# A MetaFormer layer with a pooled-expert end on one core: wide down products, the last unit's rows turned on PE, and attention's sum in two tiles

## The chip, the cores and the metric

One of the eight cores of a Trainium2 chip. The metric is device microseconds of one execution; the runs before have a median of 1470.79 us (three runs, 1468.45 to 1473.43).

## What is computed

The input has four images of 128 channels and 128 x 128 positions. Two halves of the work follow each other:

```
x = x + conv(ln_c(x)) + conv(transposed)       # per token: three layer norms,
                                               # att = W_out(silu(y1)), t += att,
                                               # t += sigmoid(recep) * value(relu(key)^2)
t  = tokens of x;  z = ln(t)                   # 16384 tokens per image
p  = softmax over tokens of (gate_w z + gate_b)     # 64 experts
topv, topi = top 8 tokens of each expert
pooled = sum_k topv[k] * z[topi[k]]            # one row per image and expert
out = W2(gelu(W1 pooled + b1)) + b2            # 128 -> 512 -> 128, an expert's own W1, W2
t[topi[k]] += topv[k] * out                    # scatter add
```

The first half is dense; the second picks rows, so it can end only when the last token's logits are known.

## The kernel before, in words

The tokens come in `UNITS` = 64 units of 1024 (two images side by side, 512 tokens of each); pair q = 0 is units 0 to 31, q = 1 units 32 to 63. The program is written as one software pipeline: every engine has a function `step(i)` that is called for i = -4 to 65 (`run_steps`, L248), the steps 5 to 56 in two hardware loops that are unrolled four times, the others written out. In step i an engine works on several units at once, by letter: i itself (key, value and recep products), e = i+1, f = i+2, a = i+3 and d = i+4 (the earlier stages of units that follow), b = i-1 (the residual sum that ends a unit, x1) and c = i-2 (the gate logits). The order of work on an engine is the order in which its `step` is written; engines meet by semaphores alone.

What the change touches of a step:

- **DVE** (L634): z2 = second norm of unit e (L623), x1 of unit b (L648) and its statistics, statistics of d and a, z3 = last norm of b (L623), silu, the 32 x 32 transpose of z3 into `z3_cut` (L680), the maximum of c's logits (L684), rk (L692), attention's sum t1 of f (L699) and its statistics (L617), the index scan of c's maxima (L703), z0 of d (L709). t1 is one tile: before L699 DVE waits for `res_ready` of unit f-1 (L696), that is, for POOL to have read the tile.
- **POOL** (L374): two wide operations on t0 of unit a (L380, L383), the rstd of four norms (L355 to L362, where L359 is the power), res = t1 + x of unit e (L394), and copies of c's eight maxima and indices (L407, L408).
- **PE** (L913): rows are turned by `turn_all` (L883), and z2 of e waits for x1 of b, since both use the PSUM tile `misc`.
- **The way of a unit's z3 to the gate product:** after DVE's transpose, SP writes the blocks to DRAM in four pieces (L293) and reads them back turned into `tn` (L297); PE multiplies them with the gate weights (L948), ACT adds the bias (L523). DVE waits for the logits of c before it transposes z3 of b (L676), in every step.

After the last step, q = 1: `find` and `locate` (L729, L742) get the eight row numbers of each expert, `gather` (L432) fetches the rows by eight indirect DMAs on POOL's queue (L440), `picked_stats`, `picked_ln` and `pool_picked` norm and pool them (L771, L443, L779), PE turns the pooled rows, and the experts begin. They go in 16 lots of four: `up` (L1001; 512 columns per expert, the four experts in four column groups), ACT's copy (L590), `turn_up` (L1012), DVE adds the bias (L835), ACT's gelu (L601), `down` (L1024). `down` makes, for each of the four experts, four products of 128 columns that are summed over the chunks f in PSUM. Between, DVE makes the shares of the scatter (`add_share`, L818). After all lots the results are copied, turned, given their bias, turned back (L840 to L853, L1044 to L1054), multiplied with the shares (L1061), added to the rows (L857) and scattered (L458). The weights of a lot are 2 MB in two halves (up, down), in a ring of seven (`RING`): lots 0 to 2 have their own tiles and are loaded at the start, lots 3 to 6 lie in tiles of the dense half, and lots 7 to 15 take the place of lots that are done (L334 to L345).

Of the kernel before, what the change touches and what calls it, by code (L numbers as in the profile page):

```python
# [14 lines left out]
P = 128  # L15
# [37 lines left out]
UNROLL = 4  # L53
Z1_FIRST = 4
# [6 lines left out]
def metaformer_kernel(nc, x, cst, wff, outs):  # L61
    ctx = ExitStack()
    with ctx:
# [29 lines left out]
        t1 = sb("t1_tok", [P, GROUPS, P])  # L93
# [63 lines left out]
        shift = sb("pool_shift", [P, 2])  # L157
# [3 lines left out]
        hact = sb("expert_hidden", [P, 2, FC * FG * BATCH])  # L161
# [8 lines left out]
        part = t1[:, :, :].rearrange("p g c -> p (g c)")  # L170
        up_sb = z1[:, :, :].rearrange("p (a g) c -> p a (g c)", a=2)
        down_sb = [z1, t1]
# [35 lines left out]
        z3_parked = sem("z3_parked")  # L208
        z3_blocked, tn_loaded = sem("z3_blocked"), [sem("tn_loaded0"), sem("tn_loaded1")]
# [59 lines left out]
        def _(sp):  # L269
# [8 lines left out]
            def step(i):  # L278
# [41 lines left out]
            run_steps(sp, step, {0: load_first, UNITS: load_hidden})  # L320
# [31 lines left out]
        def ln_on_pool(s, base, stat, var, neg_mu, shift, rs, n):  # L352

            tt = nc.gpsimd.tensor_tensor
            tt(out=var, in0=stat[:, :, 2], in1=eps_sum[:, n, :], op=ALU.add).then_inc(s, 1)  # L355
# [3 lines left out]
            tt(out=rs, in0=var, in1=g_half[:, :], op=ALU.pow).then_inc(s, 1)  # L359
# [5 lines left out]
        def _(pool):  # L365
# [8 lines left out]
            def step(i):  # L374
# [15 lines left out]
                if real(e):  # L390
# [3 lines left out]
                    nc.gpsimd.tensor_tensor(out=res[:, e[0] % 2, :, :], in0=t1[:, :, :], in1=xt[:, e[0] % 4, :, :],  # L394
# [37 lines left out]
            def gather(q):  # L432
# [3 lines left out]
                pool.wait_ge(rows_ready, q + 1)  # L436

                pool.wait_ge(res_ready, UNITS - 2)
                for k in range(TOPK):
                    nc.gpsimd.indirect_dma_start(out=picked[:, q * TOPK + k, :], out_offset=None, in_=rows_of(q),  # L440
                                                 in_offset=row_index(q, k)).then_inc(gathered[k], 16)

            def picked_ln(q):  # L443
                pool.wait_ge(g_stats_ready, q + 1)
                ln_on_pool(g_ln, lambda k: pool.wait_ge(g_ln, q * LN_STEPS[3] + k), g_st[q][:, :, :],
                           g_va[:, q, :], None, None, g_rstd[:, q, :], 3)
# [3 lines left out]
            picked_ln(1)  # L450

# [653 lines left out]
```

## Time and profile before

| | |
|---|---|
| median of three runs | 1470.79 us |
| the profiled execution, device time | 1469.61 us |
| its span in the profile | 1467.8 us |
| mean granted TensorE clock | 0.976 |
| busy PE, DVE, POOL, ACT | 92%, 86%, 80%, 78% of the span |

The page's 40 slices show PE at nine tenths or more from slice 3 to 34 and at full clock there, then a hole of two to three slices (PE at 1 to 6 tenths, clock 5 to 7 tenths, about 1320 to 1375 us), a full stretch while the DMA engines are at 6 to 7 tenths, and an end in which PE is nearly idle. Shares of busy time are averages over these stages; each is read for itself.

### The profile page before, as it was taken

Reading aid. Unit: us, or ns where it says so; the run is one execution under the profiler, and the core shown is the slowest. Engines: PE = TensorE matmul, PEld = TensorE weight load, DVE = VectorE, ACT = ScalarE, POOL = GpSimd, SP = SyncE. Lnnn points to the kernel's source line nnn. Section 1 sums busy time; section 2 is a strip of 40 time slices with the busy share of each in tenths; the row PEclk is TensorE's granted clock in tenths of the full one; section 3 lists DMA queues with packets and bytes.
Section 4 is the critical chain, followed back from the end, with each engine's and each line's share of the span. In section 5 each row is a group of like instructions: output and inputs, shape, how many; then the busy total and the mean of one; then the engine's idle time right before and its main releaser. Section 6 shows DMA issues by size and latency. Waiting matters only on the chain.

```text
span 1467.8 us, 23218 instructions
## 1 busy us (share of the span) xinstructions
PE 1354.2 (92%) x6552; PEld 885.6 (60%) x6552; DVE 1262.3 (86%) x2688; ACT 1144.8 (78%) x1651; POOL 1178.7 (80%) x1012
## 2 busy tenths in 40 slices
PE   3889999999999999999999999999999999991692
PEld 2656666666666666666666666666666666650362
DVE  4699999999999999999999999999999999876551
ACT  3679888889888888888888988888988888861220
POOL 6788889988888998888998888998888899633204
PEclk9999999999999999999999999999999999995797
DMA  2163323233333233332323332323333223227670
GB/s 86 34 239 116 115 94 106 89 113 114 114 100 100 92 108 114 114 110 90 101 100 115 114 114 96 100 89 114 114 114 100 100 93 118 77 91 256 258 329 29
DMA packets 70332, 171.49 MB, mean 117 GB/s; under 512 B 8208, under 2 KB 40976, under 8 KB 66064
## 3 DMA queue, kind: packets, MB, share of 16 engines
q1 hardware_dynamic: 69264, 168.85, 33.5%
q0 software_dynamic: 1024, 2.10, 0.5%
q8 instruction: 21, 0.34, 0.1%
q14 instruction: 23, 0.19, 0.0%
HBM read 102.76 MB, written 68.16 MB: 116 GB/s over the span
## 4 chain that ended last, share of the span: by engine, by line
PE 75%; DVE 16%; POOL 3%; issue 3%; DMA 1%; ACT 1%; SPq 0%; DVEq 0%; POOLq 0%
PE kv L908 24%; PE key L893 18%; PE misc L883 11%; PE misc L967 8%; PE misc L893 6%; PE misc L948 5%; DVE work L709 4%; DVE work L623 3%; DVE stats L617 3%; DVE t_tok L699 2%; DVE unit_index L703 1%; DVE x_tok L648 1%; PE key L1031 1%; PE misc L1031 1%; PE kv L1007 1%
## 5 line engine op out<-in xcount | busy, mean ns | idle before, releaser
L908 PE MATMUL kv<-hidden,constants 128*128 128x512 f32 x1024 | 498.0, 599 | 2.1 <-ACT hidden L475 2.1
L359 POOL TENSOR_TENSOR rstd<-var,minus_half 128x8 f32<-128x8 f32 x256 | 425.5, 1662 | 15.0
L470 ACT ACTIVATE hidden<-key,bias_key_recep 128x1024 f32<-128x1024 f32 x256 | 282.9, 1105 | 66.9 <-PE key L893 65.0
L908 PEld LDWEIGHTS kv<-hidden,constants 128*128 128x128 f32 x1024 | 180.3, 189 | 166.3 <-issue 113.5
L475 ACT ACTIVATE hidden<-hidden 128x1024 f32<-128x1024 f32 x256 | 271.2, 1059 | 8.1
L380 POOL TENSOR_TENSOR work<-work,g_b_twice 128x1024 f32<-128x1024 f32 x64 | 202.3, 3162 | 33.4 <-DVE work L709 33.3
L893 PE MATMUL key<-y_chan_hi,w_key_recep_hi 128*128 128x512 f32 x512 | 218.5, 427 | 0.0
L479 ACT ACTIVATE z_tok<-t_tok,shift,rstd 128x128 f32<-128x128 f32 x512 | 208.9, 479 | 7.5 <-POOL shift L362 7.5
L893 PE MATMUL key<-y_chan_lo,w_key_recep_hi 128*128 128x512 f32 x512 | 201.5, 394 | 0.0
L893 PE MATMUL key<-y_chan_hi,w_key_recep_lo 128*128 128x512 f32 x512 | 200.3, 391 | 0.0
L355 POOL TENSOR_TENSOR var<-stats,eps_of_sums 128x8 f32<-128x8 f32 x256 | 110.0, 430 | 111.0 <-DVE stats L617 106.6
L617 DVE BATCH_NORM_STATS2 stats<-x_tok 128x6 f32<-128x256 f32 x512 | 183.4, 420 | 2.0 <-DMA x_tok<-x_dram 2.0
L617 DVE BATCH_NORM_STATS2 stats<-t_tok 128x6 f32<-128x256 f32 x512 | 181.2, 417 | 4.2 <-POOL t_tok L383 4.2
L883 PEld LDWEIGHTS misc<-ident,work 128*128 128x128 f32 x1024 | 114.4, 141 | 112.4 <-DVE work L623 56.4
L883 PE MATMUL misc<-ident,work 128*128 128x128 f32 x1024 | 142.6, 279 | 20.5 <-DVE work L623 7.9
L383 POOL TENSOR_TENSOR t_tok<-work,g_b_twice 128x1024 f32<-128x1024 f32 x64 | 155.1, 2423 | 5.0
L394 POOL TENSOR_TENSOR residual_tok<-t_tok,x_tok 128x1024 f32<-128x1024 f32 x64 | 151.9, 2374 | 0.0
L699 DVE TENSOR_TENSOR t_tok<-t_tok,misc 128x512 f32<-128x512 f32 x128 | 82.6, 684 | 71.6 <-PE misc L967 41.1
L709 DVE TENSOR_SCALAR work<-x_tok,stats,rstd 128x128 f32<-128x128 f32 x512 | 137.2, 344 | 7.3 <-POOL rstd L359 7.3
L530 ACT ACTIVATE work<-misc,bias_key_recep 128x512 f32<-128x512 f32 x128 | 87.6, 689 | 66.3 <-PE misc L893 66.1
L967 PEld LDWEIGHTS misc<-constants,work 128*128 128x128 f32 x1024 | 127.2, 196 | 10.8 <-DVE work L632 5.9
L967 PE MATMUL misc<-constants,work 128*128 128x128 f32 x1024 | 128.1, 279 | 4.8 <-DVE work L632 4.8
(168 smaller groups left out, 2131.7 us busy)
## 6 DMA issues: line engine op xcount, KB each, us to landing
x_tok<-x_dram SPq DMA_DIRECT2D x64, 512.0 KB, 4.0
out_dram<-x_tok SPq DMA_DIRECT2D x64, 512.0 KB, 2.7
z_parked_rows<-z_blocks SPq DMA_DIRECT2D x256, 128.0 KB, 3.5
work<-z_parked_rows SPq DMA_DIRECT2D x64, 512.0 KB, 3.2
expert_weights<-wff_dram SPq DMA_DIRECT2D x16, 1024.0 KB, 9.4
work<-wff_dram SPq DMA_DIRECT2D x8, 1024.0 KB, 13.0
hidden<-wff_dram SPq DMA_DIRECT2D x4, 1024.0 KB, 8.7
x_tok<-wff_dram SPq DMA_DIRECT2D x4, 1024.0 KB, 11.2
```

The source lines that it names most:

```text
L359: tt(out=rs, in0=var, in1=g_half[:, :], op=ALU.pow).then_inc(s, 1)
L380: nc.gpsimd.tensor_tensor(out=z0, in0=z0, in1=gb0[:, 0:1, :].to_broadcast([P, GROUPS, P]), op=ALU.mult).then_inc(t0_steps, 1)
L383: nc.gpsimd.tensor_tensor(out=t0[:, a[0] % 2, :, :], in0=z0, in1=gb0[:, 1:2, :].to_broadcast([P, GROUPS, P]), op=ALU.add).then_inc(t0_step ...
L470: nc.scalar.activation(hid[:, ch, :], kps[ch % 2][:, :], ACT.Relu, bias=bias_kr[:, ch:ch + 1]).then_inc(relu_done, 1)
L475: nc.scalar.activation(hid[:, ch, :], hid[:, ch, :], ACT.Square).then_inc(sq_done, 1)
L479: last = nc.scalar.activation(z1[:, g, :], t0[:, u[0] % 2, g, :], ACT.Identity, bias=shift1[:, g:g + 1], scale=rstd[1][:, g:g + 1])
L617: last = nc.vector.bn_stats(st[n][:, g:g + 2, :].rearrange("p a s -> p (a s)"), pair(src, g))
L709: last = ts(z0[:, g, :], xt[:, d[0] % 4, g, :], st[0][:, g, 1:2], rstd[0][:, g:g + 1], ALU.subtract, ALU.mult)
L883: last = turn(ms[:, g * P:(g + 1) * P], src(g), ident[:, :])
L893: last = mm(dst[:, h * HALF:(h + 1) * HALF], wt[:, w:w + P], y[:, i[0] % 2, h * HALF:(h + 1) * HALF], start=(n == 0), stop=(n == 2))
L908: last = mm(kv[:, h * HALF:(h + 1) * HALF], col("w_value")[:, ch * P:(ch + 1) * P], hid[:, ch, h * HALF:(h + 1) * HALF], start=(ch == 0), ...
L967: last = mm(ms[:, g * P:(g + 1) * P], sl[:, g * P:(g + 1) * P], col("w_out"), start=True, stop=True)
```

## The change

1. **Attention's sum in two tiles**: t1 gets two buffers, and L699 waits for the res of unit f-2 instead of f-1. In the same place DVE's index scan of c stands ahead of t1 instead of behind its statistics.
2. **The way of the last units**: in the steps that are written out, DVE transposes z3 of b ahead of its wait for the logits of c (SP then waits for the gate product of b-1 before the fourth block). For the last unit, 63, no block is parked: PE turns z3 with `turn_all`, ACT copies it into `tn` in the order of the blocks, and the gate product reads that.
3. **Rows found in two parts**: `locate` makes the row numbers of the first two and then of the other six (`FOUND`), and `gather` starts after the first part. For q = 1 the picked rows are normed and pooled as six and two (`PICK_PARTS`).
4. **Loads**: lot 3 is asked for after step 63, and lot 6 no longer waits for the gathers.
5. **Down products**: one product of 512 columns per expert, with 32 stationary columns (four chunks of the hidden layer by four images, the rest zeros that POOL writes once), so all 16 pairs of chunks are formed and four are used. ACT copies the result, PE turns it chunk by chunk, and DVE sums over the chunks with a reduction and adds the bias, lot by lot. The copies, turns and sums after the last lot go.

```diff
-        t1 = sb("t1_tok", [P, GROUPS, P])
+        t1 = sb("t1_tok", [P, 2, GROUPS, P])
...
@@ SP step
-                if real(b):
+                if real(b) and b != LAST:
                     wait(sp, z3_blocked, b)
                     for ti in range(BLOCKS):
+                        if ti == BLOCKS - 1:
+                            wait(sp, gate_done, at(b, -1))
...
-            run_steps(sp, step, {0: load_first, UNITS: load_hidden})
+            run_steps(sp, step, {0: load_first, UNITS - 1: load_hidden})
...
-            sp.wait_ge(z3_blocked, UNITS)
+            sp.wait_ge(z3_turned, 1)
             load_lot(RING_OWN + 2)
             sp.wait_ge(gate_done, UNITS)
-            for k in range(TOPK):
-                sp.wait_ge(gathered[k], 16 * 2)
-            for g in range(RING_OWN + 3, RING):
-                load_lot(g)
+            load_lot(RING_OWN + 3)
@@ POOL
                 for k in range(TOPK):
+                    for n, (first, _) in enumerate(FOUND):
+                        if k == first:
+                            pool.wait_ge(rows_ready, q * len(FOUND) + n + 1)
                     nc.gpsimd.indirect_dma_start(...)
...
+            pool.wait_ge(exp_ready, UNITS)
+            nc.gpsimd.memset(hact, 0.0).then_inc(hact_zeroed, 1)
@@ ACT
+                if c == LAST:
+                    act.wait_ge(z3_turned, 1)
+                    nc.scalar.activation(tn.rearrange("p (i g r) -> p g i r", i=BLOCKS, r=32),
+                                         ms[:, :].rearrange("p (g i r) -> p g i r", i=BLOCKS, r=32),
+                                         ACT.Copy).then_inc(tn_turned, 1)
...
+            for g in range(LOTS + 2):
+                if g < LOTS:
+                    copy_up(g)
+                if 1 <= g <= LOTS:
+                    gelu(g - 1)
+                if g >= 2:
+                    copy_down(g - 2)
@@ DVE step
+                if real(c) and c[1] is not None:
                     wait(dve, lg_ready, c)
-                if real(b):
+                if real(b) and b != LAST:
                     wait(dve, z_ready[3], b)
                     nc.vector.transpose(...)
                 if real(c):
+                    if c[1] is None:
+                        wait(dve, lg_ready, c)
                     nc.vector.max(...)
...
+                if real(c):
+                    nc.vector.max_index(...).then_inc(index_ready, 1)
                 if real(f):
-                    wait(dve, res_ready, at(f, -1))
+                    wait(dve, res_ready, at(f, -2))
...
-                if real(c):
-                    nc.vector.max_index(...).then_inc(index_ready, 1)
@@ DVE experts
+            def sum_down(g):
+                dve.wait_ge(down_turned, g + 1)
+                then(nc.vector.tensor_reduce(
+                    out=summed[:, g % 2, :, :],
+                    in_=kps[1][:, HALF * (g % 2):HALF * (g % 2 + 1)].rearrange("p (f e r) -> p e r f", f=FC, r=32)[:, :, 0:BATCH, :],
+                    axis=AX.X, op=ALU.add))
+                tt(ffn_t[...], summed[:, g % 2, :, :], col("ffn_b2")[...], ALU.add).then_inc(down_summed, 1)
...
+                if g >= 3:
+                    sum_down(g - 3)
@@ PE
+                if c == LAST:
+                    pe.wait_ge(z_ready[3], UNITS)
+                    turn_all(lambda g: z3[:, g, :], z3_turned, (lg_ready, at(c, -1)))
+                    pe.wait_ge(tn_turned, 1)
+                elif real(c):
+                    wait_dma(pe, tn_loaded[c[0] % 2], c, 2)
...
                 for e in range(FG):
-                    for f in range(FC):
-                        w = (e * FC + f) * P
-                        last = mm(dst[32 * e:32 * e + BATCH, o:o + P],
-                                  hact[:, g % 2, (f * FG + e) * BATCH:(f * FG + e + 1) * BATCH],
-                                  ring[g % RING][1][:, w:w + P], start=(f == 0), stop=(f == FC - 1))
+                    last = mm(ms[32 * e:32 * e + 32, HALF * (g % 2):HALF * (g % 2 + 1)], hact[:, g % 2, e, :],
+                              ring[g % RING][1][:, e * FC * P:(e + 1) * FC * P], start=True, stop=True)
...
+            def turn_down(g):
+                pe.wait_ge(down_copied, g + 1)
+                if g >= 2:
+                    pe.wait_ge(down_summed, g - 1)
+                for f in range(FC):
+                    o = HALF * (g % 2) + f * (P - BATCH)
+                    last = turn(kps[1][:, o:o + P], down_sb[:, g % 2, f * P:(f + 1) * P], ident[:, :])
+                last.then_inc(down_turned, 1)
```

Two places where the order moves. The first is DVE's step in the hardware loops: z_blocks is the transposed z3, unit_max and unit_index the eight maxima and their places, work<-work,kv is rk, t_tok<-t_tok,misc is t1. Before:

```order
L680 STREAM_TRANSPOSE z_blocks<-work 128x8x4x32
L684 MAX unit_max<-logits 128x8
L686 TENSOR_SCALAR unit_neg_max<-unit_max 128x1
L692 SCALAR_TENSOR_TENSOR work<-work,kv 128x1024
L699 TENSOR_TENSOR t_tok<-t_tok,misc 128x512 x2
L617 BN_STATS stats<-t_tok 128x6 x4
L703 MAX_INDEX unit_index<-unit_max,logits 128x8
L709 TENSOR_SCALAR work<-x_tok,stats,rstd 128x128 x8
```

and now:

```order
L709 STREAM_TRANSPOSE z_blocks<-work 128x8x4x32
L714 MAX unit_max<-logits 128x8
L716 TENSOR_SCALAR unit_neg_max<-unit_max 128x1
L722 SCALAR_TENSOR_TENSOR work<-work,kv 128x1024
L725 MAX_INDEX unit_index<-unit_max,logits 128x8
L731 TENSOR_TENSOR t_tok<-t_tok,misc 128x512 x2
L645 BN_STATS stats<-t_tok 128x6 x4
L739 TENSOR_SCALAR work<-x_tok,stats,rstd 128x128 x8
```

The index scan went from behind t1's statistics to ahead of t1; nothing else changed places. The second is PE in the last lots: kv<-..,pooled_chan is `up`, key<-ident,z_tok is `turn_up`, and misc<-..,expert_hidden is `down`. Before:

```order
L1007 MATMUL kv<-expert_weights,pooled_chan 4x512 x4
L1021 MATMUL key<-ident,z_tok 128x128 x4
L1031 MATMUL misc<-work,expert_hidden 4x128 x16
L1021 MATMUL key<-ident,z_tok 128x128 x4
L1031 MATMUL misc<-expert_weights,expert_hidden 4x128 x32
L1047 MATMUL kv<-ident,z_tok 128x128 x8
L1047 MATMUL key<-ident,t_tok 128x128 x8
L1052 MATMUL misc<-ident,expert_out_chan 128x128 x2
```

and now (exp_scratch holds the hidden layer, z_blocks the copied products):

```order
L1052 MATMUL kv<-expert_weights,pooled_chan 4x512 x4
L1066 MATMUL key<-ident,z_tok 128x128 x4
L1076 MATMUL misc<-work,exp_scratch 32x512 x4
L1087 MATMUL key<-ident,z_blocks 128x128 x4
L1066 MATMUL key<-ident,z_tok 128x128 x4
L1076 MATMUL misc<-expert_weights,exp_scratch 32x512 x4
L1087 MATMUL key<-ident,z_blocks 128x128 x4
L1076 MATMUL misc<-expert_weights,exp_scratch 32x512 x4
L1087 MATMUL key<-ident,z_blocks 128x128 x8
L1102 MATMUL misc<-ident,expert_out_chan 128x128 x2
```

Sixteen narrow products of a lot became four wide ones and four turns, and the sixteen turns after the last lot are gone.

## Rows read from the trace of the kernel before

**Rows 1.** The gate products of three units in the timeline (start us, us, engine).

```profile
106.78 1.08 PE L948 MATMUL misc<-work,w_gate_centred 128*64 128x512 f32 x4
...
1261.51 1.08 PE L948 MATMUL misc<-work,w_gate_centred 128*64 128x512 f32 x4
...
1281.01 1.08 PE L948 MATMUL misc<-work,w_gate_centred 128*64 128x512 f32 x4
```

**Rows 2.** Timeline of one unit in the hardware loop, POOL, DVE and PE.

```profile
728.17 2.37 POOL L394 TENSOR_TENSOR residual_tok<-t_tok,x_tok 128x1024 f32<-128x1024 f32 x1
...
730.66 1.29 DVE L699 TENSOR_TENSOR t_tok<-t_tok,misc 128x512 f32<-128x512 f32 x2 [1.15 <-PE misc L967]
...
733.26 0.69 DVE L703 FIND_INDEX8 unit_index<-unit_max,logits 128x8 uint32<-128x512 f32 x1
...
733.73 1.64 POOL L359 TENSOR_TENSOR rstd<-var,minus_half 128x8 f32<-128x8 f32 x1
...
735.90 1.23 DVE L623 TENSOR_TENSOR work<-t_tok,rstd 128x1024 f32<-128x1024 f32 x1
...
737.88 1.17 PE L883 MATMUL misc<-ident,work 128*128 128x128 f32 x8
```

**Rows 3.** Timeline of the last units' z3, gate products and logits.

```profile
1320.25 1.25 DVE L680 STREAM_TRANSPOSE z_blocks<-work 128x1024 f32<-128x1024 f32 x1 [3.58 <-ACT logits L523]
...
1329.96 1.23 DVE L623 TENSOR_TENSOR work<-x_tok,rstd 128x1024 f32<-128x1024 f32 x1 [2.07 <-POOL rstd L359]
...
1331.21 1.98 PE L948 MATMUL misc<-work,w_gate_centred 128*64 128x512 f32 x4 [6.24 <-DMA work<-z_parked_rows]
...
1343.08 1.98 PE L948 MATMUL misc<-work,w_gate_centred 128*64 128x512 f32 x4 [9.89 <-DMA work<-z_parked_rows]
...
1345.92 0.69 DVE L684 MAX8 unit_max<-logits 128x8 f32<-128x512 f32 x1 [7.81 <-ACT logits L523]
```

**Rows 4.** Two prices from the timeline: eight turns at the start, a PSUM copy late.

```profile
23.30 1.94 PE L883 MATMUL misc<-ident,z_tok 128*128 128x128 f32 x8 [7.31 <-DVE w_key_recep_lo L719]
...
1359.14 1.02 ACT L583 ACTIVATE t_tok<-key 128x1024 f32<-128x1024 f32 x1 [10.00 <-PE key L992]
```

**Rows 5.** The chain of waits from `locate` to the first `up` (start us, us, what).

```profile
1349.49 3.35 DVE t_tok L747 x16
...
1353.69 0.18 DVE rows L759
...
1354.73 1.05 POOL x_tok L440
...
1363.85 2.49 DMA x_tok<-out_dram,rows
...
1369.92 0.62 DVE pooled L795 x2
...
1373.21 3.31 PE kv L1007 x13
```

**Rows 6.** The chain of waits through one lot of the experts, and the tail's start.

```profile
1412.66 1.97 PE misc L1031 x29
...
1414.95 0.86 PE kv L1007 x5
1415.81 0.59 PE key L1021 x4
...
1437.95 0.45 PE misc L1052 x2
```

**Rows 7.** Windows: busy PE, PEld, DVE, ACT, POOL (instructions), granted clock, DMA share, GB/s.

```profile
1373.20:1434.60 61.40, 61.15 (x705) 37.00 (x706) 33.38 (x47) 14.84 (x33) 0.00 (x0) 0.98 0.77 309
...
1420.00:1425.00 5.00, 5.00 (x64) 3.31 (x64) 3.17 (x6) 1.29 (x4) 0.00 (x0) 1.00 0.58 244
```

**Rows 8.** Timeline late in the dense half: POOL and DVE at the same time.

```profile
1297.84 2.35 POOL L394 TENSOR_TENSOR residual_tok<-t_tok,x_tok 128x1024 f32<-128x1024 f32 x1
1297.91 3.36 DVE L623 TENSOR_TENSOR work<-x_tok,rstd 128x1024 f32<-128x1024 f32 x1 [0.26 <-POOL rstd L359]
```

More of the change, by code:

```diff
@@ L776, in picked_stats @@
                                               pair(picked, q * TOPK + k))
-                last.then_inc(g_stats_ready, 1)
+                    if k + 2 in [end for _, end in PICK_PARTS[q]]:
+                        last.then_inc(g_stats_ready, 1)
             def pool_picked(q):
-                dve.wait_ge(g_ln, (q + 1) * LN_STEPS[3])
-                then(stt(out=weight[:, q, :], in0=prob[:, q, :], scalar=STD[3], in1=g_rstd[:, q, :],
-                         op0=ALU.mult, op1=ALU.mult))
-                then(stt(out=shift_junk[:, q, :], in0=weight[:, q, :], scalar=-1.0, in1=g_st[q][:, :, 1],
-                         op0=ALU.mult, op1=ALU.mult, accum_out=shift[:, q:q + 1]))
@@ L787, in pool_picked @@
-                for k in range(TOPK):
-                    row, wk = picked[:, q * TOPK + k, :], weight[:, q, k:k + 1]
-                    dst = pooled[:, q, k % 2, :]
-                    if k == 0:
-                        last = ts(dst, row, wk, shift[:, q:q + 1], ALU.mult, ALU.add)
-                    elif k == 1:
-                        last = ts(dst, row, wk, None, ALU.mult)
-                    else:
-                        last = stt(out=dst, in0=row, scalar=wk, in1=dst, op0=ALU.mult, op1=ALU.add)
-                    if k % 2:
-                        then(last)
@@ L798, in pool_picked @@
-                tt(pooled[:, q, 0, :], pooled[:, q, 0, :], pooled[:, q, 1, :], ALU.add).then_inc(pooling, 1)
+                for n, (a, b) in enumerate(PICK_PARTS[q]):
+                    dve.wait_ge(g_ln, (q + n + 1) * LN_STEPS[3])
+                    then(stt(out=weight[:, q, a:b], in0=prob[:, q, a:b], scalar=STD[3], in1=g_rstd[:, q, a:b],
+                             op0=ALU.mult, op1=ALU.mult))
+                    then(stt(out=shift_junk[:, q, a:b], in0=weight[:, q, a:b], scalar=-1.0, in1=g_st[q][:, a:b, 1],
+                             op0=ALU.mult, op1=ALU.mult, accum_out=shift[:, q, n:n + 1]))
+                    for k in range(a, b):
+                        row, wk = picked[:, q * TOPK + k, :], weight[:, q, k:k + 1]
+                        dst = pooled[:, q, k % 2, :]
+                        if k == 0:
+                            last = ts(dst, row, wk, shift[:, q, 0:1], ALU.mult, ALU.add)
+                        elif k == 1:
+                            last = ts(dst, row, wk, None, ALU.mult)
+                        else:
+                            last = stt(out=dst, in0=row, scalar=wk, in1=dst, op0=ALU.mult, op1=ALU.add)
+                        if k % 2:
+                            then(last)
@@ L800, in _ @@
+                if n:
+                    last = stt(out=pooled[:, q, 0, :], in0=pooled[:, q, 0, :], scalar=shift[:, q, 1:2],
+                               in1=pooled[:, q, 1, :], op0=ALU.add, op1=ALU.add)
+                else:
+                    last = tt(pooled[:, q, 0, :], pooled[:, q, 0, :], pooled[:, q, 1, :], ALU.add)
+                last.then_inc(pooling, 1)
             run_steps(dve, step, {1 - AHEAD: split_weights, UNITS - 3: lambda: find(0), UNITS - 2: lambda: locate(0),
```

119 lines of the change are left out of this document (61 added, 58 removed).

## The prediction

> **What bounds the kernel now.** I read three stages, each from its own view. All times are of the profiled execution, whose span is 1467.8 us and whose own time is 1469.61 us; the median of the runs is 1.18 us above that, and a measurement of this kernel can tell about 0.3% (4.4 us) from no change.
>
> *The dense half.* From the gate product of unit 0 at 106.78 to that of unit 58 at 1261.51 there are 58 intervals [rows 1]: 1154.73 / 58 = 19.91 us each. The next interval, in which PE still issues every instruction of a full unit but DVE and POOL have no more z0 and t0 to make, is 19.50. So PE alone needs 19.50, and 0.41 us of each unit are something else. The timeline of one unit [rows 2] shows what: DVE is idle for 1.15 us, from 729.51, before t1 (L699). The view gives PE's L967 as the releaser, but DVE starts 0.12 us after POOL's residual L394 ends (730.54, then 730.66), and the wait on L394 stands first in the code. From t1 on DVE goes through its statistics, the index scan, z0, z2 (735.90) and x1, and PE's turn of z2 (L883) waits for x1. The same DVE chain gives z0 to POOL, whose work leads to the next L394. This loop of POOL and DVE sets the unit, and PE is dragged along with it.
>
> *The hole.* Between the logits of unit 61 and the first `up` at 1373.21 everything is a chain: z3 of unit 62 is transposed only after those logits (3.58 us idle ahead of it), parked, read back and multiplied at 1331.21; only after its logits is unit 63 transposed, multiplied at 1343.08, and the last maximum starts at 1345.92 [rows 3]. Then come the scans, the row numbers, eight gathers and the pooling [rows 5].
>
> *The experts.* PE is busy 61.15 of the 61.40 us from 1373.20 [rows 7], at clock 0.98. But the loads are near as long: 309 GB/s over 61.4 us is 19.0 MB, a share of 0.77 is 47.3 us of full DMA engines, and they end inside 1420 to 1425 (share 0.58, so about 1423). After 1434.6 a tail runs to the span's end; its part from 1437.95 [rows 6] is not touched.
>
> **The change, part by part.**
>
> *t1 in two tiles, and the index scan ahead of it.* The scan (0.69 and some hundredths for loading its eight values) goes into the 1.15 us in which DVE idles, and L394 is off the path. DVE reaches t1 at about 730.25: 0.4 earlier. The statistics are 0.4 earlier, so POOL's rstd of z2 (L359, ending 735.37) is too, and z2 can start at about 735.05 instead of 735.90, since the scan no longer stands between. x1 comes 0.85 earlier where PE needs 0.41. Hence PE becomes the bound: 19.50 per unit, 58 x 0.41 = **23.8 us**. Late next is ACT's chain from key's first chunk to y1, on which the gate product waits; it held the 19.50 in the row, but I see no room beyond. Bounds: 0 (another loop may close at 19.9) and 25.5, with 1.7 more in the first units, where L699 waits for L394 too. I take 23.8, as the 19.50 row is nearest: it has the full work of ACT and PE in it.
>
> *The way of units 62 and 63.* For unit 62 the transpose no longer waits for logits: 3.58 us, less the 1.03 by which the second row arithmetic of `locate` for q = 0 delays x1 on DVE (the scans end at 1352.84, the row numbers at 1353.87 for q = 1 [rows 5]), so 2.5 us: its gate product runs from 1328.7 to 1330.7. A gate product's end to the maximum is 0.86 (1345.06 to 1345.92), so its logits are there at 1331.5. z3 of unit 63 is ready at 1331.19 [rows 3], unchanged. Then PE's eight turns, 1.94 us at the start [rows 4] and at most 1.17 in the loop [rows 2]; the gate products of the hole take 1.98 against 1.08 in the loop [rows 3, 1], as the page's clock of 5 to 7 tenths has it (mostly 1.2 GHz), so I take 1.94: 1331.6 to 1333.5. ACT's exponential of unit 62 ends at about 1333.4, hidden beside the turns; if not hidden it costs up to 0.9. ACT's copy is 1.02 [rows 4], at most twice that for the blocked order. The gate product takes 1.98, the logits 0.86: the maximum starts at 1337.6 instead of 1345.92, **8.3 us** (6.5 to 9.5).
>
> *Rows in two parts.* The eight scans take 3.35, the arithmetic 1.03, and the gathers go at (1363.85 - 1354.73) / 7 = 1.30 each. Now two gathers run while DVE scans the other six and repeats the arithmetic; the third starts 0.86 behind the second arithmetic, which ends 1.03 later than the only one did. Relative to the maximum the last gather moves by 2 x 1.30 - 1.03 = **1.6 us** (0.5 to 2).
>
> *Pooling in six and two.* From the last landing (1366.34) to the first `up` it is 6.87 us [rows 5], with eight rows at 0.31 each behind POOL's second power. Six of them, 1.9, now run beside that power (1.64 [rows 2]); some of it comes back as a second set of weights: **1.7 us** (0 to 2). The hole loses 8.3 + 1.6 + 1.7 = 11.6.
>
> *Loads.* Lot 3 goes into SP's queue ahead of unit 63's x1 store, which lands some 5 us later for it (2 MB at 19.0 / 47.3 = 0.4 MB/us). Behind that store wait lot 4 and the gathers of q = 1; the gathers start near 1344, ten us later, so it costs nothing. Lots 4 to 6 are in by about 1350, the first `up` is at 1361.6. POOL's memset lies behind the gathers and is hidden by the pooling.
>
> *The experts.* A lot of PE's is 1.97 for `down`, 0.32 shared by its last and the first of `up`, 0.86 for `up`, 0.59 for four turns [rows 6]: 3.74. The wide `down` has the shape of `up` with 32 stationary columns instead of 4: 0.86 where the four go side by side, as `up`'s do, and 3.44 where they don't. I take 0.97 with a third of the 0.32. Four turns more are 0.59: 3.12 per lot. ACT adds a copy of half of 1.02 to each lot. DVE, at 33.38 / 16 = 2.1 per lot [rows 7], adds two small operations of 0.18 to 0.69 [rows 5, 2]: 2.5 to 3.5, taken as 2.7, as a result has 16 columns. PE alone would end the last `down` at 61.4 - 16 x 0.62 = 51.5 us after the first `up`. The loads of lots 7 to 15 can't go much faster: they begin 2 us after the first `up`, as a slot must be free, and 47.3 us of full engines end at 49.3, now 49.8; with one us to land and the last product the end is 51.3. Both limits meet, and I take 51.8. Behind it come a copy, four turns and a sum, 2.0 instead of the 3.35 from 1434.6 to 1437.95, so the final turns start at 53.8 and not 64.7: **10.9 us** (8 to 13).
>
> The Trainium skill, TensorEngine Tiling (Array Packing), section Key Properties, says that changing the tiling mode drains TensorE, and the new order goes between 32 and 128 columns four times per lot instead of two. By the rows the 0.59 and 0.86 were taken between such changes and hold their price; were each of the two new changes another 0.1 (an estimate from the 0.32), a lot would be 3.3 and the time some 3 us longer.
>
> **The sum:** 23.8 + 11.6 + 10.9 = 46.3. Against 1469.6 this is 1423.3, with the 1.18 of the median **1424.5 us**.
>
> **The rivals.**
>
> *Another loop takes the unit.* For it: DVE has 19.91 - 1.15 = 18.8 us of work in 19.5, and ACT no room to speak of. Against: the 19.50 interval. The unit stays at 19.8 or above, less than 8 of the 23.8 us: 1440 to 1448. Chance 0.14.
>
> *PE's clock falls in the experts.* If PE waits for weights near the end and the clock drops to the lower level for three lots, each costs 3.1 more: 1434. For it: the page's clock is at 5 to 7 tenths in the hole, where PE waits. Against: the waits would be under 2 us each. 0.07.
>
> *The wide products don't go side by side.* A lot is 3.12 + 2.58 = 5.7, 16 x 1.96 = 31 more than now instead of 10 less: 1466. `up` speaks against it. 0.03.
>
> *z2 and POOL collide (the other side).* When POOL's L394 was running as DVE's L623 began, the latter took 3.36 instead of 1.23 [rows 8, 2], 2.13 more. t1 and z2 now move against POOL's work. If z2 came just behind the start of POOL's wide operation in every unit, x1 would be 2.13 - 0.85 = 1.3 later than now: 58 x 1.3 = 75 us more and 23.8 not won, 1524. It decides from about 27 of the 58 units on. Against: POOL copies the maxima between that rstd and its next wide operation, while z2 waits for the rstd alone. 0.04.
>
> The Trainium skill, SBUF — State Buffer, section Who interferes with whom, has this as an exclusive lock between VectorE with two SBUF inputs and a GpSimd operation that reads SBUF. By that rule the trace agrees (3.36 against 1.23).
>
> *The edits take nothing off the path*, as other waits end at the same time: within 0.3%. 0.02.
>
> **How the numbers follow.** The forecast has 0.70, with its own range 1417 to 1434 from the bounds of the terms. The range goes on to 1443, into the first rival, and leaves out the rest of it, the last three and a little below 1416. Faster: 0.70 + 0.14 + 0.07 = 0.91; same 0.03 + 0.02 = 0.05, as 1466 is near that bound; slower 0.04.
>
> **What would show it.** Gate products 19.5 us apart, t1 no longer 0.12 behind POOL's residual; the last maximum 56.6 us behind the gate product of unit 59 (now 64.9 after 1281.01); the first `up` 80.6 behind it (now 92.2); the final turns 54 us after the first `up`, with the loads ending within 3 us of the last `down`. Units of 19.8 or more would make the first term wrong, a wide `down` of over 1.2 us the third.

## The result, and the profile after

The changed kernel takes **1419.57 us** (median of four runs, 1417.33 to 1420.37) against 1469.65 for the kernel before beside it: a ratio of 0.9653, 95% interval 0.963 to 0.9675. The forecast was 1424.5 with a range of 1416 to 1443. The profiled execution has a span of 1417.0 us, 50.8 less than before; the sum of the forecast was 46.3.

The page's shares of the chain of waits that ended last, by engine, kernel after:

```profile
PE 89%; DVE 3%; DMA 2%; POOL 2%; issue 2%; ACT 1%; SPq 0%; POOLq 0%; DVEq 0%; ACTq 0%
```

PE is the bound nearly everywhere. The gate products of units 0, 58 and 59 in the timeline of after answer to [rows 1]:

```profile
100.51 1.08 PE L993 MATMUL misc<-work,w_gate_centred 128*64 128x512 f32 x4
...
1230.57 1.08 PE L993 MATMUL misc<-work,w_gate_centred 128*64 128x512 f32 x4
...
1250.06 1.08 PE L993 MATMUL misc<-work,w_gate_centred 128*64 128x512 f32 x4
```

(1230.57 - 100.51) / 58 = 19.48 us a unit, where 19.91 was and 19.50 was expected. And the first one comes 6.3 us earlier, which the forecast's sum did not have. One unit in the loop, POOL, DVE and PE, answers to [rows 2]:

```profile
708.78 2.38 POOL L397 TENSOR_TENSOR residual_tok<-t_tok,x_tok 128x1024 f32<-128x1024 f32 x1
...
709.95 0.69 DVE L725 FIND_INDEX8 unit_index<-unit_max,logits 128x8 uint32<-128x512 f32 x1
...
710.55 1.27 DVE L731 TENSOR_TENSOR t_tok<-t_tok,misc 128x512 f32<-128x512 f32 x2
...
715.38 1.23 DVE L651 TENSOR_TENSOR work<-t_tok,rstd 128x1024 f32<-128x1024 f32 x1
...
717.95 1.04 PE L924 MATMUL misc<-ident,work 128*128 128x128 f32 x8
```

t1 (L731) begins 0.61 before POOL's residual ends (711.16), with no idle time ahead of it. The last two units, in the timeline, answer to [rows 3]:

```profile
1286.93 1.25 DVE L709 STREAM_TRANSPOSE z_blocks<-work 128x1024 f32<-128x1024 f32 x1 [0.20 <-DVE work L651]
...
1299.15 1.23 DVE L651 TENSOR_TENSOR work<-x_tok,rstd 128x1024 f32<-128x1024 f32 x1 [2.08 <-POOL rstd L362]
...
1300.43 1.97 PE L924 MATMUL misc<-ident,work 128*128 128x128 f32 x8 [1.60 <-DVE work L651]
...
1302.43 1.02 ACT L527 ACTIVATE work<-misc 128x1024 f32<-128x1024 f32 x1 [0.42 <-PE misc L924]
...
1303.51 1.98 PE L993 MATMUL misc<-work,w_gate_centred 128*64 128x512 f32 x4 [1.11 <-ACT work L527]
...
1306.35 0.69 DVE L714 MAX8 unit_max<-logits 128x8 f32<-128x512 f32 x1 [3.10 <-ACT logits L535]
```

Unit 62's rows are transposed without waiting (0.20 instead of 3.58), and unit 63's go by PE and ACT: the last maximum is 56.29 us behind unit 59's gate product (64.91 before, 56.6 forecast). Then the gathers, in the chain of waits, with SP's loads in the timeline of the same stretch; they answer to [rows 5]:

```profile
1315.61 0.94 POOL x_tok L444
...
1319.35 5.46 DMA x_tok<-out_dram,rows
...
1325.70 1.37 POOL g_rstd L362
...
1331.84 3.22 PE kv L1052 x16
```

```profile
1305.21 0.80 SPq L311 DMA_DIRECT2D x_tok<-wff_dram  x2
1306.05 2.31 SPq L311 DMA_DIRECT2D work<-wff_dram  x4
```

The sixth gather takes 5.46 us to land, where the last one before took 2.49. Six loads of 1 MB each stand in SP's queue from 1305.21 on, and the last of them lands at 1324.63, when the last three gathers land as well (1324.81 to 1325.16). Last, the experts: three windows, and the end of the chain, which answer to [rows 7, 6]:

```profile
1340.00:1345.00 5.00, 5.00 (x41) 1.65 (x36) 4.11 (x9) 2.31 (x5) 0.00 (x0) 1.00 0.95 351
1345.00:1350.00 5.00, 5.00 (x44) 1.70 (x36) 3.69 (x10) 2.32 (x5) 0.00 (x0) 1.00 1.02 428
...
1370.00:1380.00 10.00, 7.11 (x56) 2.23 (x48) 5.84 (x11) 2.90 (x6) 0.00 (x0) 1.00 1.01 424
```

```profile
1357.08 21.95 DMA expert_weights<-wff_dram
...
1379.08 1.05 PE kv L1052 x8
...
1384.32 1.04 PE misc L1076 x8
...
1386.03 0.67 PE key L1087 x4
...
1387.31 0.42 PE misc L1102 x2
```

The final turns start 55.47 us behind the first `up` (64.74 before, 53.8 forecast). The loads run at 424 GB/s, a share of 1.01, to 1380, and PE waits for them near the end: the chain goes through a load issued at 1357.08.

### The profile page after: what moved, and what is told of

It is laid out like the page before. It is cut to its first block, busy times and chain, and to the rows that moved or that the text cites. A ratio compares the mean times of both kernels' runs of the same rounds, so it can differ in the third digit from the quotient of the medians.

```text
span 1417.0 us, 22646 instructions
## 1 busy us (share of the span) xinstructions
PE 1325.0 (94%) x6224; PEld 870.9 (61%) x6224; DVE 1255.2 (89%) x2726; ACT 1147.8 (81%) x1668; POOL 1181.8 (83%) x1015
## 4 chain that ended last, share of the span: by engine, by line
PE 89%; DVE 3%; DMA 2%; POOL 2%; issue 2%; ACT 1%; SPq 0%; POOLq 0%; DVEq 0%; ACTq 0%
PE kv L949 31%; PE key L934 25%; PE misc L924 12%; PE misc L1012 8%; PE misc L934 6%; PE misc L993 5%; DMA expert_weights<-wff_dram 2%; POOL rstd L362 1%; PE misc L1076 1%; PE kv L1052 1%; DVE stats L645 1%; POOL out_dram L465 1%; DVE work L739 0%; DMA x_tok<-out_dram,rows 0%; DVE work L651 0%
## 5 line engine op out<-in xcount | busy, mean ns | idle before, releaser
L358 POOL TENSOR_TENSOR var<-stats,eps_of_sums 128x8 f32<-128x8 f32 x256 | 171.4, 670 | 104.4 <-DVE stats L645 98.5
L924 PEld LDWEIGHTS misc<-ident,work 128*128 128x128 f32 x1032 | 121.9, 142 | 81.1 <-issue 64.0
L924 PE MATMUL misc<-ident,work 128*128 128x128 f32 x1032 | 136.3, 276 | 11.4 <-DVE work L651 8.0
L686 DVE TENSOR_TENSOR y_chan_lo<-misc,y_chan_hi 128x512 fp32r<-128x512 f32 x128 | 82.5, 686 | 59.4 <-ACT y_chan_hi L509 59.2
```

The costliest lines, as they stand in the source:

```text
L358: tt(out=var, in0=stat[:, :, 2], in1=eps_sum[:, n, 0:width], op=ALU.add).then_inc(s, 1)
L924: last = turn(ms[:, g * P:(g + 1) * P], src(g), ident[:, :])
```

## The experiments

Every kernel's span is cut at the same six places: the gate product of unit 0; that of unit 59 (the mean of the 59 intervals stands in the table); the last maximum; the start of the last gather; the first `up`; the final turns (L1102). All in us, one profile each; the last column is the median of the runs.

| kernel | first gate | a unit | to last maximum | to last gather | to first `up` | to final turns | rest | median |
|---|---|---|---|---|---|---|---|---|
| before | 106.78 | 19.902 | 64.91 | 17.93 | 9.36 | 64.74 | 29.84 | 1469.65 |
| after | 100.51 | 19.484 | 56.29 | 15.50 | 9.99 | 55.47 | 29.70 | 1419.57 |
| e1 | 100.58 | 19.491 | 64.26 | 17.94 | 9.36 | 65.22 | 30.15 | 1439.49 |
| e2 | 103.83 | 19.498 | 56.36 | 15.50 | 9.28 | 56.77 | 29.91 | 1421.91 |
| e3 | 106.71 | 19.615 | 56.30 | 15.51 | 10.10 | 55.41 | 29.73 | 1432.45 |
| e4 | 103.74 | 19.501 | 56.70 | 15.51 | 7.66 | 54.84 | 29.73 | 1419.78 |
| e5 | 100.57 | 19.503 | 56.15 | 18.16 | 7.80 | 56.50 | 29.71 | 1420.30 |
| e6 | 100.36 | 19.485 | 55.97 | 15.50 | 10.38 | 54.31 | 29.80 | 1419.86 |
| e7 | 103.45 | 19.486 | 55.96 | 15.52 | 10.33 | 64.99 | 29.76 | 1430.02 |
| e8 | 103.89 | 19.501 | 56.40 | 15.51 | 8.24 | 52.87 | 29.70 | 1416.30 |
| e9 | 100.44 | 19.490 | 55.98 | 15.50 | 11.31 | 54.92 | 29.74 | 1418.53 |
| e10 | 100.46 | 19.491 | 64.40 | 15.51 | 10.06 | 55.95 | 29.76 | 1428.67 |
| e11 | 100.45 | 19.501 | 55.99 | 15.52 | 9.45 | 57.74 | 29.83 | 1420.78 |
| e12 | 100.66 | 19.502 | 56.19 | 17.78 | 9.35 | 56.20 | 29.79 | 1423.85 |

Read the table by columns: where the code of a stage is the same, the differences show how much one profile can tell. A unit and the way to the last gather repeat within 0.02 us. From the last gather to the first `up` the code of after gives 8.24 to 10.33 (after, e2, e3, e7, e8, e10), and from there to the final turns the experts' code of after gives 54.31 to 57.74 (after, e2 to e6, e10 to e12).

### e1: the dense half alone

```diff
 (kernel before)
-        t1 = sb("t1_tok", [P, GROUPS, P])
+        t1 = sb("t1_tok", [P, 2, GROUPS, P])
...
-                    wait(dve, res_ready, at(f, -1))
+                    wait(dve, res_ready, at(f, -2))
...
 (max_index of unit c now ahead of t1's sum)
```

> The kernel before with the dense half of the change alone: attention's sum in two tiles (its wait one unit further back) and the index scan ahead of that sum; the end is as before. Theory (the dense half gives all that the trace of after shows ahead of the last gate, and the end's edits give nothing there): 58 units x 0.426 us = 24.7 and 6.3 at the start, so 1469.7 - 31.0 = 1438.7 us, first gate at 100.5 us of the span, 19.48 us from gate to gate. Rival (the 6.3 us at the start come from another part of the change): 1445.0 us, first gate at 106.8.

Measured: 1439.49 us, ratio 0.9793 (0.9778 to 0.9808), the first gate at 100.58, 19.491 a unit; the stages of the end are as before. The theory's time came; what its 6.3 us are made of did not hold, as e3 and e4 show.

### e2 and e3: one half of the dense edit each

```diff
 (e2: after)
-                if real(c):
-                    nc.vector.max_index(...)
                 if real(f):
...
                     stats(2, t1[:, f[0] % 2, :, :], ...)
+                if real(c):
+                    nc.vector.max_index(...)
```

> The changed kernel with the index scan put back behind the statistics of attention's sum; two tiles stay. Theory (two tiles alone already take POOL's residual out of the way of the sum, PE is then the bound, and the scan beside PE's work costs nothing): 19.48 us a unit as in after, 1419.6 us within 1.5. Rival (the unit's 0.43 us come from the scan's new place, since DVE's order sets when the sum begins): 19.9 us a unit, 1419.6 + 24.7 = 1444 us.

```diff
 (e3: after)
-        t1 = sb("t1_tok", [P, 2, GROUPS, P])
+        t1 = sb("t1_tok", [P, GROUPS, P])
...
-                    wait(dve, res_ready, at(f, -2))
+                    wait(dve, res_ready, at(f, -1))
```

> The changed kernel with attention's sum in one tile again, so that it waits for the residual of the unit ahead; the index scan stays ahead of it. Theory (in the loop the scan fills the time in which DVE would wait, 0.69 of 1.15 us, and PE's other stalls had slack; at the start there is no scan yet to fill it): 19.5 to 19.6 us a unit and the start's 6.3 us lost, 1419.6 + 6.3 + 0 to 7 = 1426 to 1433 us. Rival (the second tile is what does it): 19.9 us a unit and 106.8 at the first gate, 1419.6 + 31 = 1450 us.

Measured: e2 19.498 a unit, e3 19.615, as the theory had it. Two tiles alone win all of the 0.42 but 0.01; the scan's new place adds nothing to them, and without them it wins 0.29. Of the 14.0 us between the spans of e3 and after, 59 x 0.13 = 7.7 are the units and 6.2 the start.

The start needs two views. First, the timeline of DVE and POOL ahead of the first gate product, in e3 and then, behind it, in e4, which has two tiles:

```profile
89.34 2.39 POOL L397 TENSOR_TENSOR residual_tok<-t_tok,x_tok 128x1024 f32<-128x1024 f32 x1
91.76 1.29 DVE L731 TENSOR_TENSOR t_tok<-t_tok,misc 128x512 f32<-128x512 f32 x2 [2.06 <-POOL residual_tok L397]
...
96.51 2.35 POOL L383 TENSOR_TENSOR work<-work,g_b_twice 128x1024 f32<-128x1024 f32 x1
...
96.58 3.36 DVE L651 TENSOR_TENSOR work<-t_tok,rstd 128x1024 f32<-128x1024 f32 x1
99.86 1.27 DVE L676 TENSOR_TENSOR x_tok<-residual_tok,misc 128x512 f32<-128x512 f32 x2
```

```profile
89.83 1.51 DVE L733 TENSOR_TENSOR t_tok<-t_tok,misc 128x512 f32<-128x512 f32 x2
...
95.74 1.22 DVE L653 TENSOR_TENSOR work<-t_tok,rstd 128x1024 f32<-128x1024 f32 x1
...
96.88 1.27 DVE L678 TENSOR_TENSOR x_tok<-residual_tok,misc 128x512 f32<-128x512 f32 x2
```

With one tile, t1 waits 2.06 us for POOL's residual. z2 is 0.84 later for it, and thereby comes 0.07 behind the start of a wide POOL operation: 3.36 us instead of 1.22. Together 2.98, and the first gates are 106.71 - 103.74 = 2.97 apart. The second tile is worth **3.0 us** at the start. With two tiles z2 comes 0.17 ahead of that operation (95.91), and POOL pays instead: 3.30 us. The Trainium skill (SBUF — State Buffer, section Who interferes with whom) has such a pair as an exclusive lock. These rows agree. Both profiles have the late clock of the next paragraphs; one tile with the early clock was not measured.

Second, attention's first sixteen products in the timeline of after, and of e4:

```profile
48.29 2.05 PE L1012 MATMUL misc<-constants,work 128*128 128x128 f32 x16 [1.08 <-DVE work L660]
```

```profile
48.20 3.61 PE L1014 MATMUL misc<-constants,work 128*128 128x128 f32 x16 [1.09 <-DVE work L662]
```

The program up to there and the start of the group are the same, the time is not: 0.13 us a product, which the loop's products have too, against 0.23. PE had its full clock, 2.4 GHz, in after as the group ran, and the lower level, 1.2 GHz, in e4 until late in it: the clock's record in the trace begins with the full clock, at 47.6 us in after and at 51.5 in e4. What PE did before is the same: eight turns of 1.94 us and six key products. The group is 1.56 longer in e4, which is half of what follows. The other half is a second meeting of z2 and POOL, in the timeline of e4 and then of after:

```profile
55.99 2.36 POOL L385 TENSOR_TENSOR work<-work,g_b_twice 128x1024 f32<-128x1024 f32 x1
56.07 3.37 DVE L653 TENSOR_TENSOR work<-t_tok,rstd 128x1024 f32<-128x1024 f32 x1 [0.15 <-POOL rstd L364]
```

```profile
54.68 1.23 DVE L651 TENSOR_TENSOR work<-t_tok,rstd 128x1024 f32<-128x1024 f32 x1
```

z2 starts 1.39 later in e4, 0.08 behind the start of POOL's wide operation, and takes 2.14 more. The first gate products of the two-tile kernels lie at 100.4 to 100.7 (eight of them, all at full clock through the group, and none with this meeting) or at 103.5 to 103.9 (e2, e4, e7 and e8, all with the lower clock in most of the group, and all with the meeting), whichever their edits, which lie behind the start but for e2's scan; so **3.2 us** of after's 50.8 go with when the clock rose in that run, not with the change.

### e4: the seventh lot loaded behind the gathers

```diff
             sp.wait_ge(gate_done, UNITS)
+            for k in range(TOPK):
+                sp.wait_ge(gathered[k], 16 * 2)
             load_lot(RING_OWN + 3)
```

> The changed kernel with the loads of the seventh lot waiting again until the second half's eight row gathers have landed. Theory (in after the last gathers queue behind this lot's 2 MB: 5.46 us from issue to landing against 2.49 before): the gathers land 2.5 us behind their issue, the first up product comes 2.3 to 3 us earlier, the lot lands in the hole behind them and delays nothing, 1419.6 - 2.6 = 1417.0 us. Rival 1 (the transfer bound only moves: the loads of the experts start and end as late as now): the first up product is earlier but the final turns are not, 1419.6 us. Rival 2 (the gathers are slow on their own account, since six of them are issued closer together): gathers still land 5 us behind, 1419.6 us or later.

The chain of waits of e4:

```profile
1326.49 2.48 DMA x_tok<-out_dram,rows
...
1334.15 3.60 PE kv L1054 x16
```

The last gather lands 2.48 us behind its issue, and the first `up` is 7.66 behind it instead of 9.99. So these 2.3 us were the load's price in after's profile; over the six profiles with after's code there (8.24 to 10.33) it is 0.6 to 2.7. Whether they reach the end is not shown. In e4 the final turns keep their distance from the first `up` (54.84), but e11, with the same late load, has the longest such stage of all kernels with the new products, 57.74. The time, 1419.78 us, tells nothing: its runs go from 1416.14 to 1421.61, and its profile started with the late clock.

### e5, e6, e12 and e11: rows and pooling in one part

```diff
 (e5, e12)
-FOUND = ((0, 2), (2, TOPK))
+FOUND = ((0, TOPK),)
 (e6, e12; e11 with e4's edit)
-PICK_PARTS = {0: ((0, TOPK),), 1: ((0, TOPK - 2), (TOPK - 2, TOPK))}
+PICK_PARTS = {0: ((0, TOPK),), 1: ((0, TOPK),)}
```

> The changed kernel with the rows of a half found in one part again (eight scans, then the row arithmetic, then eight gathers). From the last unit's maximum to the start of the last gather before took 17.93 us and after 15.50. Theory (in after the last gathers queue behind the seventh lot's load until 1324.6 us whatever the rows do, so a part of those 2.43 us is given away): the last gather starts 2.4 us later, behind the load, and lands 2.5 us on; the stage from the 60th gate to the first up product grows from 81.78 to 83.7 us, +1.9. Rival 1 (as the prediction sized it): +1.6, 83.4. Rival 2 (no loss to the load): +2.4 or more, 84.2.

> The changed kernel with the second half's rows pooled in one part again. Theory (the two parts save nothing in after, since its last two pairs of rows come together at 1324.9 us behind the seventh lot's load: from the last statistics to the first up product after has 6.15 us and before 6.35): the stage from the 60th gate to the first up product 81.8 to 82.1 us, +0.2. Rival (the 1.7 us of the prediction are there): 83.5 us.

> The changed kernel with the rows found in one part and the rows pooled in one part. Alone, the first cost 0.33 us and the second 0.07 us in the stage from the 60th gate to the first up product. Theory (either part alone reaches the end that the seventh lot's load sets, so each covers for the other): without both, the last gather starts behind that load, lands 2.5 us on, and 6.35 us of pooling follow: 83.8 us, +2.0. Rival 1 (the two effects are independent): 81.78 + 0.4 = 82.2 us. Rival 2 (the prediction's 1.6 and 1.7 us are both there): 85.1 us.

> The kernel with the seventh lot loaded behind the gathers (79.87 us from the 60th gate to the first up product), its second half's rows pooled in one part. Theory (with the load out of the way the last rows come 1.25 us apart again, and the two parts are worth what was forecast): 79.87 + 1.7 = 81.6 us. Rival (two parts are worth nothing at any time): 79.9 us.

Measured from unit 59's gate to the first `up`: after 81.78, e5 82.11 (+0.3, less than any expectation), e6 81.85 (+0.1, as expected), e12 83.32 (+1.5, between the theory and its first rival), e4 79.87, e11 80.96 (+1.1, below the theory). Whole stages scatter too much for that; the columns don't. Rows in one part: the last gather starts 18.16 and 17.78 us behind the maximum instead of 15.50, so two parts win 2.3 to 2.7. Pooling: from the end of the last statistics to the first `up` it is 6.35 in all three kernels with one part (e6, e11, e12), and 4.66 to 4.67 with two parts where the last rows come one by one (e4, e5, e9). That is 1.69, the 1.7 of the prediction. But in after it is 6.15, and the two parts win 0.2: its last two pairs of rows come together, and POOL's first power starts only with them. e5's last gathers start behind the load and so keep the 1.69: what one edit loses the other gets back, which is why either alone looks worthless.

### e10: unit 63 by the round trip again

```diff
-LAST = (UNITS - 1, None)
+LAST = None
...
-                if real(c) and c[1] is not None:
+                if real(c):
                     wait(dve, lg_ready, c)
...
-            sp.wait_ge(z3_turned, 1)
+            sp.wait_ge(z3_blocked, UNITS)
...
-            run_steps(sp, step, {0: load_first, UNITS - 1: load_hidden})
+            run_steps(sp, step, {0: load_first, UNITS: load_hidden})
```

> The changed kernel with the last unit's rows turned as all others are, by DVE's block transpose and the round trip through device memory, and DVE's wait for the 63rd unit's logits ahead of that transpose again. Theory: from the 60th gate to the last maximum 64.3 to 64.9 us as in the kernels that have it so, in place of 56.3 (+8.0 to 8.6, forecast 8.3), and the whole stage to the first up product about 90, less what the freed transfers give back (up to 1 us). Rival (the way of the two units ahead, through the same round trip, already takes most of it): +4 or less, 86 us.

Measured: 64.40 to the last maximum, 8.1 more than after; the stage to the first `up` 89.97. The theory holds, and nothing came back.

### e7 and e8: the experts

```diff
 (e7: the experts' code of before)
-                    last = mm(ms[32 * e:32 * e + 32, ...], hact[:, g % 2, e, :],
-                              ring[g % RING][1][:, e * FC * P:(e + 1) * FC * P], start=True, stop=True)
+                    for f in range(FC):
+                        last = mm(dst[32 * e:32 * e + BATCH, o:o + P], hact[...],
+                                  ring[g % RING][1][:, w:w + P], start=(f == 0), stop=(f == FC - 1))
...
 (no turn_down, sum_down, copy_down; all sums behind the last product)
 (e8: after)
-            for g in range(RING, LOTS + 1):
-                ...
-                    load_weight(g, 0)
-                ...
-                    load_weight(g - 1, 1)
```

> The changed kernel with the experts' part of before: sixteen narrow down products a lot into one place each, all copies, turns and bias sums behind the last of them. Theory (the gain of this part is PE's shorter lot and the tail that runs beside the next lots): from the first up product to the final turns 64.7 to 65.2 us in place of 55.47, +9.3 to 9.8, 1429 us in all. Rival (part of the 9.3 us is the seven lots that now lie in place before the first up product, not the new products): +5 or less, 60 us.

> The changed kernel with no weight loads behind the first seven lots: the products of lots 7 to 15 use what lies in the ring, so those experts' weights are left out. Theory (PE's own sequence of 3.15 us a lot ends the last down product 51.1 us behind the first up product, and copy, turns, sum and bias add 2.0): 53.0 us from the first up product to the final turns; the 2.4 us up to 55.47 are what the transfers cost. Rival (the transfers also slow PE's reads or copies, or hide all of PE's lot): 50 us or less.

The end of the chain in e7, and then in e8:

```profile
1389.61 2.29 PE misc L1055 x32
1391.90 0.59 PE key L1045 x4
1392.49 4.08 PE misc L1055 x64
...
1396.59 1.24 DVE t_tok L862
...
1399.93 0.45 PE misc L1076 x2
```

```profile
1384.48 1.04 PE misc L1065 x8
...
1386.19 0.67 PE key L1076 x4
...
1387.48 0.42 PE misc L1091 x2
```

e7 needs 64.99 us from the first `up` to the final turns: the new products and the streamed tail are the whole 9.3, and that seven lots lie in place gives nothing. e8 needs 52.87, where PE's sequence of 3.15 a lot gave 53.0. So PE alone bounds the stage at 52.9, and the transfers add 2.6 in after (1.4 to 4.9 over the profiles with the same experts' code).

### e9: the seventh lot behind the sixth gather, and the later loads in the order PE frees their places

```diff
+            for k in range(TOPK - 2):
+                sp.wait_ge(gathered[k], 16 * 2)
             load_lot(RING_OWN + 3)
 
-            for g in range(RING, LOTS + 1):
+            for g in range(RING, LOTS + 2):
...
-                if g > RING:
-                    sp.wait_ge(down_done, g - RING)
-                    load_weight(g - 1, 1)
+                if g > RING + 1:
+                    sp.wait_ge(down_done, g - RING - 1)
+                    load_weight(g - 2, 1)
```

> The changed kernel with the seventh lot's load behind the sixth gather (its data moves as the eighth has landed), and the later loads issued in the order in which PE frees their places: up of lot n + 2 ahead of down of lot n. Theory: from the 60th gate to the first up product 79.9 to 80.4 us, from there to the final turns 53.3 to 54.2 (PE's bound of 53.0 all but reached), so 3 to 3.5 us less than after over both stages, 1416.3 us. Rival 1 (the load slows the last two gathers again): 81.8 us in the first stage. Rival 2 (the order of the loads does not matter since the memory's rate is full either way): 54.8 us in the second stage, 1417 us.

Both rivals came. In the chain of waits the last gather, and in SP's timeline the load that was meant to come behind it:

```profile
1321.83 6.12 DMA x_tok<-out_dram,rows
```

```profile
1321.92 0.80 SPq L311 DMA_DIRECT2D work<-wff_dram  x2
```

The load is issued 0.09 us behind the gather's start, and the gather lands at 1327.95 (the load's first MB at 1327.01): POOL's instruction for a gather lasts 0.94 us, so the two issues overlap, and the load's first MB lands ahead of the gather. The order of the later loads shows no gain (54.92, within the 54.31 to 57.74 of the old order). The time is 1418.53 us (1418.18 to 1419.59), which can't be told from after's. No version here is shown to beat the change.

## Why the prediction was right, point by point

The 50.8 us between the two spans, by the table: dense half (units 0 to 59) 24.7, start (what lies ahead of unit 0's gate product) 6.3, hole (from unit 59's gate product to the first `up`) 10.4, experts 9.3, rest 0.1. The forecast had 23.8, 0, 11.6 and 10.9. That the sum came so near is in part luck: the start gave 6.3 that no term had, and the hole and the experts gave 2.8 less than forecast.

*The dense half* was right in mechanism and size: the loop of POOL and DVE set the unit, PE sets it now, and 59 intervals, each 0.418 shorter, are 24.7. The 19.50 row was the right one to take; 19.48 came. The scan was credited with a part that e2 shows it has not: two tiles do it.

*The start* was the largest miss, and two misses in one. The bound of 1.7 us for the first units was too low, as it counted t1's wait and not what z2 then meets; the second tile is worth 3.0. The other 3.2 are the run's: before's profile has the sixteen products at 3.73 us and z2 at 56.2 us at 3.37, after's have 2.05 and 1.23.

*The last units' way*: 8.3 forecast; 8.6 between the two profiles and 8.1 by e10. Each link came as priced: turns 1.97 (1.94), copy 1.02, the exponential hidden beside the turns.

*Rows and pooling in two parts*: 1.6 and 1.7 forecast. The first is worth 2.4 between the two profiles, since the third gather starts 0.43 us behind its rows and not 0.86; the second is worth 1.69 where the rows come one by one. **The step that failed is the one on the loads.** What it called free, the later x1 store, was free: the store landed 55.1 us behind unit 59's gate product, and the gathers began at 62.6. But counted from there, the next sentence has lots 4 to 6 in by 69, with the gathers from 63 on; so by the forecast's own numbers they overlap, and that overlap was put at nothing without a reason. The lots were in at 74.6, and the gathers ran from 62.6 to 75.1. From the last gather to the first `up` after has 9.99 against e4's 7.66, 2.3 lost: the last gather lands 0.84 later, and 1.48 of the pooling's 1.69 is gone. So the hole came out at 8.6 + 2.4 + 1.7 - 2.3 = 10.4. The Trainium skill (DMA: Bandwidth & Descriptors, section Queues, rings and completion order) says that each DMA engine goes round between its queues a packet at a time. Gathers beside loads at 5.46 and 6.12 us against 2.48 alone, with the loads beside them landing 2.8 to 3.2 apart instead of 2.5, agree with a share, not with gathers that go first.

*The experts*: 53.8 forecast, 55.47 measured. The lot came at 3.15 (3.12), the last `down` of PE alone at 50.9 (51.5), the tail at 2.0 (2.0). The term that was mis-sized is the end of the loads, 49.8 plus one to land: the last one landed 52.0 behind the first `up`, and the last `down` ended at 53.5. In before the last load had landed at 51.6 (1424.80) already; the forecast read 1423 out of a window's DMA share. The first four of after's eighteen loads landed 7.1, 9.9, 14.1 and 17.6 behind the first `up`, the other fourteen 2.4 to 2.5 apart. The Trainium skill (TensorEngine Tiling (Array Packing), section Key Properties) says that a change of the tiling mode drains TensorE. The 3.3 a lot that the forecast estimated for it is not in the rows (3.15).

The rivals: no other loop took the unit (19.48); the four wide products ran side by side (1.00); of after's 64 z2 one took over 1.5 us (3.40, at 71.9 us), and the meeting at 96.6 us, which e3 has, the second tile took away. The clock's fall in the experts did not come in after, whose granted clock stayed at 1.00 from 1336 on, while PE waited 1.21 and 1.68 us for weights. But it came in e11, as its window and PE's timeline there show:

```profile
1380.00:1385.00 5.00, 5.00 (x28) 1.77 (x20) 2.48 (x5) 1.45 (x3) 0.00 (x0) 0.66 0.18 75
```

```profile
1379.88 1.35 PE L1054 MATMUL kv<-expert_weights,pooled_chan 128*4 128x512 f32 x8 [3.21 <-DMA expert_weights<-wff_dram]
...
1382.20 1.89 PE L1078 MATMUL misc<-work,exp_scratch 128*32 128x512 f32 x8
```

A load landed 3.99 us behind the one ahead, PE waited 3.21 us for it, and the clock was at the lower level, 1.2 GHz, from 1380.5 to 1383.9: eight `down` products took 1.89 us instead of 1.06. With the `up` and the turns ahead of them that is 1.6 us, where the forecast had 3.1 for a lot. No other profile with these experts has it; their longest wait there is 1.70.

## What to carry to other kernels

When a chain gets shorter, write down which transfers it now overlaps: an edit's cover moves with it, and here 2.3 us went back to a load that had been behind the gathers. Two edits that cut the same stretch can each look worthless when undone alone; undo both, and compare the pieces between fixed places rather than whole stages. A profile's start is a piece of its own, and two profiles are compared from a place behind it.

## What the runs showed of the hardware that was not expected

- The full clock comes at a time that differs between profiles whose program up to there is the same: attention's products at 48.2 us took 2.05 or 3.6 us, and with what hangs on it that is 3.2 us of the span. The windows' granted clock reads 1.00 from 30 to 60 us in after and in e4 alike, though the products there take twice their time at first. The clock's record in the trace has no entry ahead of its first full one (47.6 us in after, 51.5 in e4, 51.8 in before), and the view counts what has no entry as full. Where the record begins earlier, the windows show the low level: 0.81 and 0.68 in e1 from 30 to 50 us, and 0.67 to 0.82 in e5, e6, e9, e10 and e11.
- The clock fell once among the experts, in e11, behind a wait of PE's of 3.21 us.
- A gather issued from POOL 0.09 us ahead of a load from SP landed behind the load's first MB (e9).
- In the experts' loads, which from the fifth on land 2.4 to 2.5 us apart, nine of the eleven profiles that have them show a landing 2.9 to 4.0 behind the one ahead, in eight of them the tenth or the eleventh (31 to 36 us behind the first `up`). The two longest of these gaps, 3.99 in e11 and in e2, are in the two kernels that, of those with the new products, have the longest way to the final turns, 57.74 and 56.77. What they are stays open.
